# Four-layer transformer block: mLSTM programs unrolled, norm work spread, rounding on GpSimd, one mask product per unit

**Profile.** The page is one execution under the profiler, slowest core; times in us unless marked ns, Lnnn a source line. Parts: engine busy times, 40 slices in busy tenths (PEclk is TensorE's granted clock), DMA queues, the critical chain, the costliest instruction groups (busy, mean ns, idle before and its releaser), DMA issues. The chain is left out here.

```text
span 967.0 us, 20566 instructions
## 1 busy us (share of the span) xinstructions
PE 787.8 (81%) x6708; PEld 487.2 (50%) x6708; DVE 757.8 (78%) x1497; ACT 628.9 (65%) x1159; POOL 371.1 (38%) x383
## 2 busy tenths in 40 slices
PE   0369999999999998678889987969999978077666
PEld 0235555555555554335555556637888867032233
DVE  6757888888888998457878887763888988779978
ACT  5147888888888866665656545544666746278694
POOL 5546757667676611134434452002265520000000
PEclk9959999999999999789999998977999966589979
DMA  9533454453444430000000003000000000000013
GB/s 316 146 61 80 100 120 119 110 116 83 100 87 99 96 69 2 1 1 1 1 1 0 1 1 96 1 1 1 3 2 2 2 1 1 0 0 1 0 45 130
DMA packets 103708, 48.26 MB, mean 50 GB/s; under 512 B 75464, under 2 KB 98632, under 8 KB 103640
## 3 DMA queue, kind: packets, MB, share of 16 engines
q1 hardware_dynamic: 37592, 43.20, 15.4%
q10 hardware_dynamic: 66048, 4.20, 4.4%
HBM read 34.26 MB, written 12.58 MB: 48 GB/s over the span
## 5 line engine op out<-in xcount | busy, mean ns | idle before, releaser
L616 ACT ACTIVATE probs<-ps_exp,tile_scale 128x512 f32<-128x512 f32 x320 | 209.3, 682 | 68.6 <-PE ps_exp L693 66.6
L403 DVE TENSOR_REDUCE rowmax<-ps_max 128x2 f32<-128x256 f32 (+3 forms) x256 | 205.9, 815 | 51.6 <-PE ps_max L675 50.6
L674 PE MATMUL ps_max<-ks,qs 66*128 66x384 f16 (+3 forms) x512 | 133.5, 313 | 45.2 <-DMA qs<-zeros 26.3
L692 PE MATMUL ps_exp<-qs,ks 66*128 66x384 f16 (+3 forms) x512 | 136.3, 306 | 8.8 <-ACT probs L616 8.5
L1191 POOL TENSOR_TENSOR square<-relu 128x512 f32<-128x512 f32 x64 | 77.0, 1207 | 98.9 <-ACT relu L1155 94.5
L675 PE MATMUL ps_max<-mask_qk,ident 128*128 128x128 bf16 x512 | 106.5, 227 | 0.0
L1685 ACT ACTIVATE gate_sb<-c_g,a_t 128x128 f32<-128x128 f32 x256 | 72.9, 372 | 50.4 <-PE c_g L1880 29.2
L693 PE MATMUL ps_exp<-mask_kq,ident 128*128 128x128 bf16 x512 | 97.4, 222 | 0.0
L692 PEld LDWEIGHTS ps_exp<-qs,ks 66*128 66x128 f16 x512 | 50.4, 98 | 86.5 <-ACT probs L616 49.6
L674 PEld LDWEIGHTS ps_max<-ks,qs 66*128 66x128 f16 x512 | 51.0, 101 | 78.9 <-issue 30.0
L706 PE MATMUL ps_out<-probs,vs 128*32 128x512 f32 (+3 forms) x1024 | 89.7, 445 | 0.9 <-ACT probs L616 0.9
(11 more groups left out here) (337 smaller groups left out, 1764.7 us busy)
## 6 DMA issues: line engine op xcount, KB each, us to landing
scratch<-parts SPq DMA_DIRECT2D x128, 64.0 KB, 2.4
qs<-scratch SPq DMA_DIRECT2D x64, 128.0 KB
ks<-scratch SPq DMA_DIRECT2D x64, 128.0 KB
c_sb<-in_ctx SPq DMA_DIRECT2D x8, 512.0 KB, 8.8
x_sb<-in_x SPq DMA_DIRECT2D x8, 512.0 KB, 8.8
vs<-in_ctx ACTq DMA_DIRECT2D x32, 128.0 KB, 3.2
out<-x_sb SPq DMA_DIRECT2D x8, 512.0 KB, 2.9
qs<-maxparts SPq DMA_DIRECT2D x64, 4.0 KB, 1.7
```

The source lines that it names most:

```text
L403: nc.vector.tensor_reduce(rowmax[:, t.slot2, :].rearrange("p (g i) -> p g i", i=QB)[:, 2 * h:2 * h + 2, i], ps_max[n % 2][:, :, 0:P * (i + ...
L616: nc.scalar.activation(probs[:, prob_slot(t, e), :], ps_exp[e % 2][:], ACT.Exp, scale=tile_scale[:, t.slot:t.slot + 1]).then_inc(exp_done, 1)
L674: nc.tensor.matmul(o, qs[:, t.slot, g, P * i:P * (i + 1)], ks[:, t.slot, g, 0:P * (i + 1)], start=True, stop=False)
L692: nc.tensor.matmul(o, ks[:, t.slot, g, P * j:P * (j + 1)], qs[:, t.slot, g, P * j:POS], start=True, stop=False)
```

**Starting point.**

- median of 3 runs (lowest, highest): 976.6 us (973.36, 976.73)
- the profiled execution: time, span: 968.73 us, 967.0 us
- busy share of the span: TensorE, VectorE, ScalarE, GpSimd: 81%, 78%, 65%, 38%
- granted clock over the span: 0.914
- stretch 650 to 660 us, end of the gate preparation: granted clock 0.50
- stretch 850 to 860 us, start of the int8 products: granted clock 0.78

**Reference program.**

```python
# layer 3: mLSTM on layernorm(x) with keys and values from ctx; per batch
log_D = where(tril, cs[:, :, None] - cs[:, None, :], -inf) + ig[:, None, :]
D_mat = exp(log_D - max(log_D))
C = (qh @ kh.T) / sqrt(DH) * D_mat
h = (C / (maximum(abs(C.sum(-1)), exp(-max(log_D))) + 1e-6)) @ vh
x = x + (h - mu) / sqrt(var + 1e-5) * ln_scale
# layer 4: int8 fake-quantized FFN on y = layernorm(x)
s = sigmoid(clip) * max(abs(y)) / 127          # one number for the whole tensor
yq = clip(round(y / s), -128, 127) * s
h = silu(yq @ wg.T) * (yq @ wu.T)              # wg, wu: rows quantized alike
x = x + fake_quant(h) @ wd.T                   # again one scale for all of h
```

**Change tried.**

- In the mLSTM, GpSimd, ScalarE and VectorE have their eight batches written out, not in loops.
- The input norms of the int8 layer made ahead of it are those of batches 0 to 4 (EARLY from 6 to 5), in two groups, laid into steps 5 to 7; their square roots are taken on GpSimd by a power (0.5). Batches 5, 6 and 7 are normed behind the mLSTM, on ScalarE, GpSimd and VectorE, one each.
- The heads of batches 5 and 6, and half of batch 7, are scaled and added on ScalarE and GpSimd; VectorE does the other half of batch 7.
- Of two equal mask products at the start of each even unit, one is left out.
- In the int8 layer GpSimd rounds and clamps the input of batches 1 to 7, VectorE that of batch 0; the reductions of |h| take blocks 0 and 1 together, and 2 and 3.
- Products whose result nothing reads (`keep_busy`) are put on TensorE ahead of waits in four places: 28 at the start of the ternary FFN, 38 in the gate preparation, 44 behind the mLSTM's last batch and 26 at the start of the int8 layer.

```diff
+                    starts = isinstance(t.it, int) and t.n == -1
+                    if n == 0 and starts:
+                        keep_busy(nc, m, ps_h[0], 8)
                     if n == 0 and t.plus(1).inside():
                         turn(t.plus(1))
+                    if n == 0 and starts:
+                        keep_busy(nc, m, ps_h[0], 10)
                     if n in (1, 3, 5, 7) and t.plus(-1).inside():
                         project(t.plus(-1), (1, 3, 5, 7).index(n))
                     if n == 2 and t.plus(1).inside():
                         rank(t.plus(1))
+                    if n == 2 and starts:
+                        keep_busy(nc, m, ps_h[0], 10)
 
...
             pe.wait_ge(copied, DC * B)
-            w.turns.tensor(pe, 0, 8)
+            w.turns.tensor(pe, 0, 4)
+            keep_busy(nc, m, ps_d, 22)
+            w.turns.tensor(pe, 4, 8)
+            keep_busy(nc, m, ps_d, 16)
...
+            def x_root(turn, lo, hi):
+
+                width = (hi - lo) * TB
+                root = m.lnw[:, 5, lo * TB:hi * TB]
+                pool.wait_ge(m.ln_steps, LN_STEPS * (turn - 1) + LN_VAR)
+                nc.gpsimd.tensor_scalar(root, m.lnw[:, 4, lo * TB:hi * TB], LN_EPS, None, ALU.add).then_inc(powered, 1)
+                pool.wait_ge(powered, turn - 4)
+                nc.gpsimd.tensor_tensor(root, root, half[:, 0:width], ALU.pow).then_inc(m.ln_sqrt, 1)
+
             def step(t):
-                done = t.plus(-2)
+                before, done = t.plus(-1), t.plus(-2)
                 if t.inside():
                     widen(t, 0)
-                if done.inside() and not late(done):
+                if t.n in X_GROUPS:
+                    x_root(*X_GROUPS[t.n])
+                if done.inside():
                     scale_heads(done)
                 if t.inside():
                     widen(t, 1)
-                if done.inside() and not late(done):
+                if not t.inside() and before.inside():
+                    root(before)
+                if done.inside():
                     add_heads(done)
...
                         place_values(nxt)
-                    if u in (2, 3) and done.inside() and not late(done):
+                    if u in (2, 3) and done.inside():
                         norm_heads(done, 2 * u - 4)
                         norm_heads(done, 2 * u - 3)
-                    if static(t) and t.n == B - 1 and 1 <= u <= EARLY:
-                        input_norm(nc, act, m, u - 1)
-
-            steps(act, step, B, 2, 1, 0)
-            layer_norm_roots(nc, act, m, 8, EARLY * TB, TILES)
+                    if (t.n, u) in X_NORMS:
+                        turn, b = X_NORMS[t.n, u]
+                        act.wait_ge(m.ln_steps, LN_STEPS * turn)
+                        act.wait_ge(laid, (NJ - 1) * (b + 1))
+                        input_norm(nc, act, m, b)
+
+            for t in batches[1:-1]:
+                step(t)
+            for t, lo in ((batches[-3], 0), (batches[-2], NJ // 2)):
+                for j in range(lo, NJ):
+                    norm_heads(t, j)
+            layer_norm_roots(nc, act, m, 9, EARLY * TB, TILES)
 
         @block.vector
...
+            def own_heads(t):
+
+                c, rows = cw[:, t.slot], [(j, m.x_sb[:, t.n * TB + j, :]) for j in range(NJ // 2)]
                 wait(dve, tails, t.times(TAILS, TAILS))
                 for j, _ in rows:
                     here = heads[:, t.slot, j, :]
                     nc.vector.scalar_tensor_tensor(here, here, c[:, 2, j:j + 1], m.ln_scale[:], ALU.subtract, ALU.mult).then_inc(last_heads, 1)
-                for i, (j, x) in enumerate(rows):
-                    wait(dve, last_heads, base + i + 1)
+                for j, x in rows:
+                    wait(dve, last_heads, j + 1)
                     nc.vector.scalar_tensor_tensor(x, heads[:, t.slot, j, :], c[:, 0, j:j + 1], x, ALU.mult, ALU.add).then_inc(last_heads, 1)
-                for i, (j, x) in enumerate(rows):
-                    wait(dve, last_heads, base + 2 + i + 1)
+                for j, x in rows:
+                    wait(dve, last_heads, NJ // 2 + j + 1)
                     nc.vector.bn_stats(m.stats[:, t.n * TB + j, :], x).then_inc(x_stats, 1)
 
             def step(t):
...
                     if before.inside():
-                        tail(before, cut[j], cut[j + 1])
-                        if late(before) and j >= 2:
-                            late_heads(before, j - 2)
-                    if t.inside():
-                        take_inner(t, j)
-
-            steps(dve, step, B, 2, 1, 1)
+                        tail(before, TAIL_CUT[j], TAIL_CUT[j + 1])
+                    if t.n in X_GROUPS:
+                        turn, lo, hi = X_GROUPS[t.n]
+                        if j == 0:
+                            dve.wait_ge(x_stats, NJ * hi)
+                            layer_norm_variances(nc, dve, m, turn, lo * TB, hi * TB)
+                        if j == X_FACTORS[t.n]:
+                            layer_norm_factors(nc, dve, m, turn, lo * TB, hi * TB)
+                    if (t.n, j) in X_TOPS:
+                        input_top(nc, dve, m, X_TOPS[t.n, j])
+                    take_inner(t, j)
+
+            for t in batches[1:-1]:
+                step(t)
+            last = batches[-2]
+            tail(last, 0, TAIL_VAR)
+            input_top(nc, dve, m, EARLY - 1)
+            tail(last, TAIL_VAR, TAILS)
+            own_heads(last)
+            stats(batches[-3], 0, NJ)
+            stats(last, NJ // 2, NJ)
             dve.wait_ge(x_stats, NJ * B)
-            layer_norm_scales(nc, dve, m, 8, EARLY * TB, TILES)
+            layer_norm_scales(nc, dve, m, 9, EARLY * TB, TILES)
 
         @block.tensor
         def _(pe):
@@ -1873,8 +1899,6 @@
...
                 wait(pe, gates_done, t.times(NU, u - 1))
                 o = ps_g[u % 2]
-                if u % 2 == 0:
-                    nc.tensor.matmul(o[:], m.ident16[:], m.mask_kq[:].unsqueeze(1).broadcast_to([P, HH, P]), start=True, stop=True)
                 nc.tensor.matmul(o[:], m.ident16[:], m.mask_kq[:].unsqueeze(1).broadcast_to([P, HH, P]), start=True, stop=False)
                 for g in range(HH):
...
-                step(Tile(0, b, 2, B))
+            for t in batches[1:-1]:
+                step(t)
+            pe.wait_ge(totals, NJ * B)
+            keep_busy(nc, m, ps_s[:, 0, :], 12)
+            pe.wait_ge(tails, TAILS * (B - 1) + 9)
+            keep_busy(nc, m, ps_s[:, 0, :], 12)
+            pe.wait_ge(last_heads, 2)
+            keep_busy(nc, m, ps_s[:, 0, :], 12)
+            pe.wait_ge(x_stats, NJ * B)
+            keep_busy(nc, m, ps_s[:, 0, :], 8)
+
+
+def keep_busy(nc, m, bank, count):
+
+    for _ in range(count):
+        nc.tensor.matmul(bank[:, 0:4 * P].rearrange("p (a b) -> p a b", b=P), m.ident16[:], m.mask_kq[:].unsqueeze(1).broadcast_to([P, 4, P]),
+                         start=True, stop=True)
 
 
 def input_norm(nc, act, m, b):
...
-EARLY = 6
+EARLY = 5
+X_GROUPS = {5: (7, 0, 3), 7: (8, 3, 5)}
+X_FACTORS = {5: 3, 7: 1}
+X_NORMS = {(6, 1): (7, 0), (6, 4): (7, 1), (6, 6): (7, 2), (7, 6): (8, 3), (7, 7): (8, 4)}
+X_TOPS = {(6, 1): 0, (6, 3): 1, (7, 0): 2, (7, 3): 3}
 CELL_EPS = 1e-6
 TAILS = 21
...
-LATE_CUT = [0, 5, 15, TAILS, TAILS]
 STATS_CUT = [(0, 0), (0, 0), (0, 1), (1, NJ)]
 
...
+                nc.gpsimd.tensor_scalar(m.c_sb[:, n, :], m.x_sb[:, n, :], m.rstd[:, n:n + 1], m.nmr[:, n:n + 1], ALU.mult,
+                                        ALU.add).then_inc(pool_normed, 1)
             c.link(nc.gpsimd.memset(h_top[:], 0.0))
+
+            pool.wait_ge(scales, IN_SCALES)
+            for b in range(1, B):
+                here = y_sb[:, b * TB:(b + 1) * TB, :]
+                nc.gpsimd.tensor_scalar(here, here, step_size[:, 0, 1:2], MAGIC, ALU.mult, ALU.add).then_inc(rounded, 1)
+                pool.wait_ge(rounded, b)
+                pool.wait_ge(shifted, b)
+                nc.gpsimd.tensor_scalar(y_int[:].rearrange("p (t d) -> p t d", d=D), here, MAGIC + QMAX, MAGIC - QMAX - 1,
+                                        ALU.min, ALU.max).then_inc(clamped, 1)
 
         @block.scalar
         def _(act):
-            act.wait_ge(m.ln_steps, LN_STEPS * 8)
+            act.wait_ge(m.ln_steps, LN_STEPS * 9)
+            input_norm(nc, act, m, EARLY)
...
                     if t.inside():
                         silu_of(t, i)
-                    if i == 0 and t.plus(1).inside():
-                        round_in(t.plus(1))
-                    if i == 2 and t.plus(1).inside():
+                    if i == 2 and t.plus(1).inside() and not (isinstance(t.it, int) and t.n == -1):
...
-            def clamp_in(t):
-                wait(dve, rounded, t.times(1, 1))
-                wait(dve, shifted, t.times(1))
```

(80 more changed lines are left out.)

33 lines of the change are left out of this document (18 added, 15 removed).

**After the run.** The edit saved 0.72% of the run time.

| | before | changed |
|---|---|---|
| median of 20 runs (lowest, highest) | 972.06 us (964.65, 980.87) | 965.15 us (956.66, 979.30) |
| ratio, 95% interval | | 0.9928 [0.9899, 0.9957] |
| profiled execution: span | 967.0 us | 967.8 us |
| granted clock over the span | 0.914 | 0.933 |

The kernel became 0.72% faster, about 7 us, where 30 us were forecast.

A forecast was written before the change was run, and what follows sets the result against it. TensorE was taken to bound the mLSTM's steady stretch and VectorE to be saturated in the int8 layer; 7 + 18 + 5 + 1 + 4 - 5 = 30 us off 976.6 gave about 946 us, range 932 to 962.

The forecast's parts named there:

- the removal of an unread mask product: mLSTM: 32 mask products removed, 0.425 us each by the row, which may overlap; half taken, 7 us gained.
- Spreading the input norms over three steps, and their roots on GpSimd: mLSTM's last step: spread norms, with roots on GpSimd, should let it run nearly like the others; 18 us gained.
- Step 6, with three batches of norms on ScalarE: mLSTM step 6: now carries three batches of input norms on ScalarE; 2 us added.
- Work returned behind the mLSTM: Behind the mLSTM: batch 6's heads and two more largest-value reductions come back onto the path; 3 us added.
- Seven clamps taken off the saturated VectorE: Int8 layer: seven clamps of 0.68 us leave VectorE, busy 10.0 of 10 us; 5 us gained.
- The pairing of reductions: Int8 layer: pairing reductions brings nothing, since the elements stay.
- Batch 0 rounded on one engine: Int8 layer: batch 0 rounded on one engine; 1 us gained.
- The strongest way to the slower side: Fillers: TensorE waited for at 136 (58 us at half clock), GpSimd's rounding too slow; near 985 us; slower 0.04.
- The allowance of 4 us for a higher clock: Gate preparation and start of int8 layer: higher clock, net of fillers that real work waits for; 4 us gained.

**Why the prediction was wrong.**

Forecast were 946 us and a range of 932 to 962 us; measured were 965.15 us, 0.72% under the kernel before (ratio 0.9928 [0.9899, 0.9957]). The direction was right, the size four times too large: 30 us were forecast, 7 us came. The 976.6 us that the forecast started from were the median of three runs; that of twenty was 972.06 us.

**The main cause: the removal of an unread mask product cost TensorE its clock.** The prediction said that TensorE bounds the mLSTM's steady steps, which is right, and took 7 us off for 32 products left out. That step has the wrong sign. The second product at the start of every even unit did nothing for the result; it was 32 further products of 512 columns among many of 33, 128 and 132, and with it the granted clock held, or was soon back, until 780 us. Put back alone into the changed kernel it brought the median from 965.15 down to 950.08 us, and the mLSTM in the trace from 164.2 to 149.3 us. So the step was not worth 7 us less but about 15 us more, and this difference of 22 us is nearly all that the forecast of 30 us was off by. With the product put back the change brings 22.0 us by the medians, where the other terms of the prediction add up to 23, in part by errors that cancel, as told below. Taken alone out of the kernel before, the product's removal brought the median from 971.93 up to 983.42 us and the mLSTM from 167.4 to 186.4 us in the trace; there the three quickest of ten runs (961.37 to 972.79 us) lost nothing, so that loss is one of most executions and not of all.

The steps of the mLSTM show where it lies. A step is one batch; here it ends where VectorE starts the product of that batch's heads with their divisor, and the first is counted from the first score product (us, one trace each):

| kernel | step 0 | steps 1 to 4 | step 5 | step 6 | step 7 | first 10 us at a clock of 0.70 or less |
|---|---|---|---|---|---|---|
| before | 25.8 | 70.2 | 17.3 | 28.5 | 27.1 | 780 us |
| before, without the product | 28.1 | 86.4 | 17.2 | 28.3 | 27.9 | 710 us |
| changed | 20.9 | 67.3 | 25.4 | 28.1 | 24.1 | 750 us |
| changed, square roots later | 20.8 | 67.3 | 23.0 | 19.3 | 24.7 | 750 us |
| changed, product back | 20.9 | 68.9 | 20.8 | 18.7 | 21.6 | 780 us |
| changed, product back, square roots later | 21.5 | 68.9 | 20.7 | 19.7 | 24.5 | 790 us |
| changed, product in all units | 21.6 | 71.8 | 20.8 | 18.7 | 23.5 | 790 us |
| changed, product back, no fillers | 21.2 | 68.9 | 20.8 | 18.6 | 24.4 | 800 us |

The last column leaves out the start of the mLSTM, before 670 us. In steps 1 to 4 of the changed kernels, all at full clock, leaving the 32 products out saves 1.6 us, which would be about 3 us over all eight steps by an estimate from these rows, and not 7. In steps 5 to 7 leaving them out costs 16.5 us in the changed kernel (77.6 against 61.1 us with the product back) and 2.1 us in the one with later square roots (67.0 against 64.9 us). Between 670 and 780 us a stretch of 10 us with a mean clock of 0.70 or less stands in all three traces without the product and in none of the five with it.

**What the change did to the clock.** With the product the clock of the kernel before was 1.00 from 670 to 770 us. In the changed kernel it fell to 0.50 at about 753 us, behind 4 us in which TensorE was busy for 2.88, and stayed there for some 40 us in which TensorE was busy nearly all the time, with 75 to 87 instructions in 10 us instead of about 146. Lulls alone aren't the difference: with the product back and no fillers TensorE was busy for 8.38 and 8.56 of 10 us in two such stretches (750 to 770 us), and the clock stayed at 1.00. Nor is the product a guarantee: with it back the clock fell at 740 to 750 us (0.83), for some 4 us. The profile's busy share didn't warn of any of this. Before the removal and after it the steady steps (670 to 740 us) both read 9.6 to 10.0 of 10 us, but that share says that some product was running, and not how many columns it had; weight loads, which the profile counts apart, took 8.1 to 8.8 of 10 us beside them. The Trainium skill, TensorE: Matmul & The Clock Gate, section "What's actually happening", says that the low clock is the default and "activity releases the throttle"; the traces agree as far as with more TensorE work in the same steps the clock was held or soon restored, and they add that TensorE was shown as busy for 10.00 of 10 us at 0.50 three times in a row without it coming back.

**Spreading the input norms over three steps, and their roots on GpSimd: 18 us forecast, about 12 measured with the product in place.** The prediction took the last mLSTM step for 20 us longer than the others, by the 8 us in which ScalarE waited for the variances and by its 24 norm instructions, and gave 18 us of that to the change. The 20 us were in fact spread over the last two steps (28.5 and 27.1 us against 17.3), much of it at half clock. With the mask product in both kernels the mLSTM fell from 167.4 to 149.3 us, 18.1 us, but that the number matches is luck: 4.9 us of it are the first step, where there was half clock until 666 us before, and 1.3 us steps 1 to 4. Steps 5 to 7 gave 11.8 us, and 8.0 to 9.9 us in the three other kernels with the product. The work added to these steps isn't free at full clock either. With the product back step 5, which now has the variances of three batches and a square root, took 20.8 us where the four ahead of it took about 17.2; in the kernel without fillers, at a clock of 1.00, TensorE waited 1.7 us in it for VectorE's products and 1.4 us for GpSimd's widening. No term of the prediction had that. Step 6, with three batches of norms on ScalarE, took 18.7 us, 1.5 us more, where 2 us were forecast. Without the mask product the gain was nearly all lost to the clock: 3.2 us were left.

**Work returned behind the mLSTM: 3 us forecast, 6.0 us measured** (19.0 to 25.0 us, and 25.0 or 25.1 us in all five other traces with the spread norms). The term counted batch 6's heads and the largest-value reductions and not what GpSimd's work does to VectorE. Beside GpSimd's two passes of 2.34 us VectorE's product for the heads took 2.96 us where it had taken 1.23, and a product of 4 elements a row 2.29 us for 0.16; beside one of 1.26 us two sums took 1.92 us for 0.87. The Trainium skill, SBUF — State Buffer, section "SBUF: two separate sides", calls the port pair of the two engines an exclusive lock held for a whole instruction. The 4-element product, which ended with GpSimd's own instruction (833.05 and 833.03 us), agrees with it.

**Seven clamps taken off the saturated VectorE: about right.** 5 us were forecast and the stretch from the first product on VectorE to the largest |h| fell from 65.6 to 59.7 us. The pairing of reductions, which the prediction put at nothing because the elements stay, wasn't taken alone; a reduction of 1024 elements takes 1.21 us and two of 512 take 0.67 each by the profile's records. That is 0.13 us less a pair, about 2 us for 16 pairs by an estimate from these records, so some of the 5.9 us is likely the pairing's.

**Batch 0 rounded on one engine: 1 us forecast, 0 measured** (10.1 us both times). ScalarE's handover is saved, but VectorE's clamp took 1.50 us for 0.69 beside GpSimd's rounding, and the wait for the spreading product, behind 12 fillers, grew from 0.9 to 2.1 us.

**The fillers: not the danger named, and how much they bring isn't shown.** The strongest way to the slower side was that real work waits for 136 unread products, with GpSimd too slow for the int8 layer. Neither decided the time: taking all fillers out, with the mask product back, made the kernel 8.5 us slower in the median (958.58 against 950.08 us), and GpSimd needs 1.04 us for a clamp in a period of about 7.5 us. In one place real work did wait: from the largest of the eight maxima to VectorE's next step it took 3.2 us with fillers and 1.1 us without. The 8.5 us are of four runs each that overlap, and the two traces differ by 6.8 us: 2.7 in the ternary FFN, 2.8 from there to the first score product, 3.0 in the mLSTM, and 1.7 us back behind it. From the first product on VectorE in the int8 layer to the largest |h| it took 60.8 us with fillers and 60.7 without. The allowance of 4 us for a higher clock, net of waits, had 1.3 us of this in the changed kernel, from the last product of the ternary FFN to the first score product, and in the int8 layer nothing that these traces show. The way that the gain was in fact lost was in no sentence of the prediction, as the removed products had been read only as cost.

**What stays open.** Which quantity the chip judges isn't settled by these runs, nor why a low stretch lasted 10 us in one execution and 40 in another. The changed kernel with its square roots placed later had a 153.4 us mLSTM without the product and 153.8 with it, so the product's worth is read from medians, from the mean clocks of all runs and from two of three pairs of traces, not from every execution.

**What to carry to other kernels.**

A product that nobody reads may be what holds TensorE's clock: take it out alone first, and compare the granted clock stretch by stretch and the instructions issued per 10 us, not TensorE's busy share. A kernel whose TensorE works in many short products can lose the gain of a better schedule at one lull; here 32 products of about 0.4 us each in the trace were worth 15 us by the medians. The quickest runs can hide it: taken out of the kernel before, the same products left those as they were, and moved the median by 11 us. And work moved to GpSimd isn't free for VectorE: price it by the VectorE instructions that will run beside it.

**What the runs showed of the hardware.**

- At a granted clock of 0.50 TensorE was shown busy for 10.00 of 10 us in the changed kernel without the clock rising from 760 to 790 us; in the kernel before, in the same kind of work with one more product per two units, it rose from 0.50 to 1.00 at about 666 us, and in the changed kernel with its square roots later, without that product, after some 10 us.
- The executions of one kernel differ in TensorE's mean clock: in the changed kernel from 956.66 us at 0.934 to 979.30 us at 0.913, and in the kernel before without its second mask product from 961.37 us at 0.916 to 1001.42 us at 0.869. In the kernel before time and clock go together less: 964.27 us at 0.918 and 978.33 us at 0.919.
- A VectorE product of 128x4 elements took 2.29 us instead of 0.16 us beside a GpSimd sum of 2.34 us.
